# K projected first, v stored by token, the last weight turned one batch later

**Profiler page.** The page is one execution under the profiler, slowest core; times in us unless marked ns, Lnnn a source line. Parts: engine busy times, 40 slices in busy tenths (PEclk is TensorE's granted clock), DMA queues, the critical chain, the costliest instruction groups (busy, mean ns, idle before and its releaser), DMA issues.

```text
span 213.5 us, 4668 instructions
## 1 busy us (share of the span) xinstructions
PE 194.3 (91%) x1985; PEld 162.9 (76%) x1985; DVE 147.0 (69%) x211; ACT 86.8 (41%) x158; POOL 20.8 (10%) x45
## 2 busy tenths in 40 slices
PE   2999969909999999999989999999989999999990
PEld 1888747707877799887768898878768997789890
DVE  0525899992899869345997784538997698864133
ACT  3447987325542264135721532256322631024100
POOL 8022020000011000101101000110110001120011
PEclk9999999975999999999999999999999999999999
DMA  6999934400211520011131600103114010011011
GB/s 191 341 249 360 301 69 128 88 0 0 52 28 28 106 94 3 0 49 57 45 49 28 174 0 0 52 2 98 30 25 80 23 41 12 0 52 49 0 49 49
DMA packets 12900, 16.03 MB, mean 75 GB/s; under 512 B 5576, under 2 KB 6864, under 8 KB 12880
## 3 DMA queue, kind: packets, MB, share of 16 engines
q1 hardware_dynamic: 11392, 13.12, 24.2%
q10 hardware_dynamic: 1488, 2.62, 3.7%
HBM read 9.44 MB, written 2.10 MB: 54 GB/s over the span
## 4 chain that ended last, share of the span: by engine, by line
PE 64%; DVE 18%; ACT 6%; DMA 5%; issue 2%; SPq 2%; POOL 1%; DVEq 0%; POOLq 0%; ACTq 0%
PE ps_lin L725 13%; PE ps_lin L726 12%; PE ps_lin L727 12%; PE ps_att L792 5%; PE ps_turn L725 4%; PE ps_turn L727 4%; PE ps_turn L726 4%; PE ps_att L804 4%; DVE k_T L503 4%; DMA probs<-in_L_attn_wq_dram 3%; DMA k_diag<-k_T 2%; DVE w_lo L479 2%; DVE q_T L503 2%; PE ps_turn L816 2%; SPq L182 2%
## 5 line engine op out<-in xcount | busy, mean ns | idle before, releaser
L725 PE MATMUL ps_lin<-w_hi,feat_hi 128*128 128x512 f32 (+1 forms) x96 | 40.0, 417 | 5.5 <-ACT ps_lin L343 5.5
L726 PE MATMUL ps_lin<-w_lo,feat_hi 128*128 128x512 f32 (+1 forms) x96 | 38.6, 402 | 0.0
L727 PE MATMUL ps_lin<-w_hi,feat_lo 128*128 128x512 f32 (+1 forms) x96 | 38.2, 398 | 0.0
L725 PEld LDWEIGHTS ps_lin<-w_hi,feat_hi 128*128 128x128 f32 x96 | 18.8, 196 | 11.0 <-issue 7.0
L727 PEld LDWEIGHTS ps_lin<-w_hi,feat_lo 128*128 128x128 f32 x96 | 18.6, 194 | 4.4
L726 PEld LDWEIGHTS ps_lin<-w_lo,feat_hi 128*128 128x128 f32 x96 | 18.8, 196 | 3.5
L503 DVE STREAM_TRANSPOSE q_T<-qk_tok 128x1024 f32<-128x1024 f32 x8 | 16.2, 2022 | 7.1 <-ACT qk_tok L336 7.1
L255 POOL TENSOR_TENSOR var_eps<-moments,eps 128x1 f32<-128x1 f32 x16 | 3.2, 203 | 168.8 <-DVE moments L541 164.1
L725 PE MATMUL ps_turn<-feat_hi,down_hi 128*128 128x256 f32 x64 | 18.4, 288 | 0.0
L336 ACT COPY qk_tok<-ps_lin 128x512 f32<-128x512 f32 x16 | 9.3, 583 | 21.3 <-PE ps_lin L727 21.3
L726 PE MATMUL ps_turn<-feat_lo,down_hi 128*128 128x256 f32 x64 | 17.9, 280 | 0.0
(11 more groups left out here) (104 smaller groups left out, 384.0 us busy)
## 6 DMA issues: line engine op xcount, KB each, us to landing
k_diag<-k_T SPq DMA_DIRECT2D x32, 64.0 KB, 2.4
out_dram<-tok SPq DMA_DIRECT2D x7, 256.0 KB, 2.0
v_diag<-v_T SPq DMA_DIRECT2D x26, 64.0 KB, 2.0
x_in<-_attn_hidden_states_dram SPq DMA_DIRECT2D x3, 512.0 KB, 3.8
probs<-in_L_attn_wq_dram SPq DMA_DIRECT2D x2, 512.0 KB, 5.2
probs_T<-in_L_attn_wk_dram SPq DMA_DIRECT2D x1, 1024.0 KB, 8.3
v_diag<-in_L_attn_wv_dram SPq DMA_DIRECT2D x1, 1024.0 KB, 12.5
probs<-in_L_ffn_lora_down_dram SPq DMA_DIRECT2D x4, 256.0 KB, 11.7
```

Of the source, the lines that this page charges most:

```text
L725: nc.tensor.matmul(out, left[0], right[0], start=first, stop=False, skip_group_check=seeded)
L726: nc.tensor.matmul(out, left[0], right[1], start=False, stop=False, skip_group_check=seeded)
L727: return nc.tensor.matmul(out, left[1], right[0], start=False, stop=last, skip_group_check=seeded)
```

**Starting point.**

| | us |
|---|---|
| time, median of 3 (lowest to highest) | 216.51 (214.26 to 216.82) |
| time of the profiled execution | 215.29 |
| its span | 213.5 |
| TensorE matmul busy (share of the span) | 194.3 (91%) |
| VectorE busy | 147.0 (69%) |
| ScalarE busy | 86.8 (41%) |
| GpSimd busy | 20.8 (10%) |

**Computes.**

```
q, k, v = x@wq.T+bq, x@wk.T+bk, x@wv.T+bv                 # each to (B, S, 32 heads, 16)
probs   = softmax(einsum("bshd,bstd->bsht", q, k) / 4)
x1      = layernorm(x + einsum("bsht,bstd->bshd", probs, v).reshape(B, S, 512))
coeffs  = softmax(einsum("bk,ek->be", x1.mean(1) @ w_gate.T, lora_keys) / sqrt(128))
h       = einsum("bsi,eir->bser", x1, lora_down)
out     = layernorm(x1 + x1 @ w_org.T + einsum("be,bser,ero->bso", coeffs, h, lora_up))
```

**Patch.** k is projected before q, in the prologue and in each loop step, and bias adds and placements follow. The weights come in column blocks of 512-byte rows, all from SyncE, into buffers of their own that share memory with the split weights (each piece is overwritten by its high part or its rest). w_org is no longer turned in the prologue but in step 1, between that step's projections and scores; the split of lora_up moves to step 1 too, and that of lora_down is halved. The x tile that the residual needs is loaded again by a DMA, no longer copied by ScalarE. The bias seeds of batch 1's k come ahead of the second softmax's exponentials. q's squares are written as runs along the token and read by the scores' weight loads at a stride of 32 elements; v is stored by token with its column of ones, so the context reads it in runs of 17. TensorE multiplies a tile of zeros six times before x is there. Cut to its core:

```diff
+        with nc.sbuf_tensor("w_raw", [P, 4, C, D], F32) as w_raw_home, \
+                nc.sbuf_tensor("down_raw", [P, C, E * R], F32) as down_raw_home, \
+                nc.sbuf_tensor("up_raw", [P, M, D], F32) as up_raw_home:
+            w_raw = [w_raw_home[:, w] for w in range(4)]
+            down_raw, up_raw = down_raw_home[:], up_raw_home[:]
         w_hi = sb("w_hi", [P, 4, C, D], F32R)
+        down_lo = sb("down_lo", [P, C, E * R], F32R)
+        up_lo = sb("up_lo", [P, M, D], F32R)
...
+        q_T = sb("q_T", [P, U, H, J])
         k_T = sb("k_T", [P, U, J, H])
-        v_T = sb("v_T", [P, U, HD, J])
+        v_T = sb("v_T", [P, U, J, DA])
         k_diag = sb("k_diag", [P, NQ, J, H])
-        v_diag = sb("v_diag", [P, NQ, DA, J])
+        v_diag = sb("v_diag", [P, NQ, J, DA])
         probs = sb("probs", [P, U, J, H])
         probs_T = sb("probs_T", [P, U, J, H])
...
-        w_raw = [t.rearrange("p (c i) -> p c i", c=C)
...
-            def load_rows(target, weight, cols, loaded):
-                sp.dma_start(target[:, :, cols], weight[:, cols].rearrange("(c p) i -> p c i", p=P))\
...
+                for c in range(C):
+                    sp.dma_start(w_raw[w][:, c, :].rearrange("p (o i) -> p o i", o=C),
+                                 weight[:, c * P:(c + 1) * P].rearrange("(o p) i -> p o i", p=P))\
...
+            def load_pre1(b):
...
+                wait_if_any(sp, x1_made, at(b, U, 0))
+                sp.dma_start(pre1, x[b].rearrange("(u p) i -> p u i", p=P)).then_inc(pre1_loaded, 16)
...
+                sp.dma_start(bias[:, n, :], v.partition_broadcast(P)).then_inc(bias_loaded[n], 16)
             sp.dma_start(x_in[:, 0, :], x[0, 0:P]).then_inc(x0_loaded, 16)
-            load_rows(w_raw[0], wq, slice(0, D // 2), wq_first_loaded)
-            load_rows(w_raw[0], wq, slice(D // 2, D), wq_rest_loaded)
+            load_weight(1, wk)
             sp.dma_start(x_in[:, 1, :], x[0, P:]).then_inc(x_loaded, 16)
...
-            load_rows(w_raw[1], wk, slice(0, D), w_loaded[1])
...
-            load_rows(w_raw[2], wv, slice(0, D), w_loaded[2])
...
+            load_weight(0, wq)
+            load_bias(1, bk)
+            load_bias(0, bq)
+            load_weight(2, wv)
...
-            sp.wait_ge(w_turned, C)
+            sp.wait_ge(k_diag_zero, 1)
+            place_k(0, 0, qk_place(0, 1))
+            sp.wait_ge(x_turned, U)
+            sp.dma_start(x_in[:], x[1].rearrange("(u p) i -> p u i", p=P)).then_inc(x_loaded, 16)
             for c in range(C):
                 sp.dma_start(down_raw[:, c, :].rearrange("p (e r) -> p e r", e=E),
                              lora_down[:, c * P:(c + 1) * P, :].rearrange("e p r -> p e r")).then_inc(down_loaded, 16)
-            sp.wait_ge(k_diag_zero, 1)
-            place_k(0, 0, qk_place(0, 0, 1))
-            sp.wait_ge(x_turned, U)
-            sp.wait_ge(x_kept, 1)
-            sp.dma_start(x_in[:], x[1].rearrange("(u p) i -> p u i", p=P)).then_inc(x_loaded, 16)
-            place_k(1, 1, qk_place(0, 1, 1))
+            place_k(1, 1, qk_place(1, 1))
+            load_weight(3, w_org)
+            load_pre1(0)
             sp.wait_ge(v_diag_zero, 1)
+            sp.wait_ge(ones_placed, 1)
             place_v(0, 0, 1)
...
             def step(b):
                 place_v(1, at(b - 1, U, 1), at(b, U, 0), range(NQ // 2))
-                place_k(0, at(b, U, 0), at(b, 2 * U, 2))
-                place_k(1, at(b, U, 1), at(b, 2 * U, 4))
+                place_k(0, at(b, U, 0), at(b, 2 * U, qk_place(0, 1)))
+                if b == 1:
+                    sp.dma_start(up_raw, lora_up.rearrange("e r o -> (e r) o").rearrange("(m p) o -> p m o", p=P))\
+                        .then_inc(up_loaded, 16)
+                place_k(1, at(b, U, 1), at(b, 2 * U, qk_place(1, 1)))
                 if b < B - 1:
...
+                load_pre1(b)
...
+            nc.gpsimd.memset(v_T[:, :, :, HD], 1.0).then_inc(ones_placed, 1)
...
+            nc.gpsimd.memset(v_diag[:], 0.0).then_inc(v_diag_zero, 1)
...
-            pool.wait_ge(w_turned, 3 * C)
-            nc.gpsimd.memset(v_diag[:], 0.0).then_inc(v_diag_zero, 1)
...
+            def seed_k(b, u):
+                act.wait_ge(v_turned, at(b - 1, U, u + 1))
...
+            def org_high(c):
+                act.wait_ge(org_turned, c + 1)
+                nc.scalar.copy(w_hi[:, 3, c, :], ps_turn[:, c % 2, :]).then_inc(org_hi_made, 1)
             def step(b):
-                seed_first_qk(b, 0)
-                x_hi_for_v(b)
-                seed_first_qk(b, 1)
+                if b > 1:
+                    seed_k(b, 0)
+                    x_for_v(b, 0)
+                    seed_k(b, 1)
+                keep(b, 0, 1)
+                seed_qk(b, 0, 0)
...
+                keep(b, 1, 1)
+                seed_qk(b, 1, 0)
+                if b == 1:
+                    org_high(0)
+                    org_high(1)
...
-                keep(b, 0, 1)
-                seed_qk(b, 1, 1)
+                seed_v(b, 0)
                 keep(b, 1, 0)
-                seed_v(b, 0)
-                keep(b, 1, 1)
                 seed_v(b, 1)
-                keep_x(b)
+                if b == 1:
+                    org_high(2)
+                    org_high(3)
+                    act.wait_ge(up_loaded, 16)
+                    up_high(0)
...
             act.wait_ge(pads_ready, 1)
+            keep(0, 0, 1)
+            act.wait_ge(bias_loaded[0], 16)
+            seed_qk(0, 0, 0)
+            weights_high(4, 5)
...
             weights_high(9, 10)
-            keep(0, 1, 1)
+            x_for_v(0, 0)
+            keep(0, 1, 0)
             seed_v(0, 1)
...
             act.wait_ge(down_loaded, 16 * C)
...
                 x_high(1, u)
+            seed_k(1, 0)
+            x_for_v(1, 0)
+            seed_k(1, 1)
+            down_high(1)
             exponentials(0, 1)
...
-                nc.vector.transpose((q_T, k_T)[w][:, u].rearrange("p j h -> p h j"), squares).then_inc(qk_turned, 1)
+                target = k_T[:, u].rearrange("p j h -> p h j") if w else q_T[:, u]
+                nc.vector.transpose(target, squares).then_inc(qk_turned, 1)
...
+                nc.vector.transpose(v_T[:, u, :, 0:HD].rearrange("p t d -> p d t"), ps_lin[:, u, :].rearrange("p (t d) -> p d t", d=HD))\
                     .then_inc(v_turned, 1)
...
                                                    ALU.mult, ALU.subtract).then_inc(h_lo_made, 1)
+            def org_low(c):
+                dve.wait_ge(org_hi_made, c + 1)
...
             def step(b, before_last_low=None):
+                turn_k(b, 0)
+                add_attention(b - 1, 0)
+                turn_k(b, 1)
+                normalise_x1(b - 1, 0)
                 turn_q(b, 0)
-                add_attention(b - 1, 0)
-                turn_k(b, 0)
+                if b == 1:
+                    org_low(0)
+                    org_low(1)
+                add_attention(b - 1, 1)
                 turn_q(b, 1)
-                normalise_x1(b - 1, 0)
-                add_attention(b - 1, 1)
-                turn_k(b, 1)
                 normalise_x1(b - 1, 1)
+                if b == 1:
+                    org_low(2)
+                    org_low(3)
+                shift_scores(b, 0)
                 turn_v(b, 0)
-                shift_scores(b, 0)
                 turn_v(b, 1)
                 clear_gate(1, v_turned, at(b, U, U))
...
+                if b == 1:
+                    up_low(1)
                 h_low(b - 1, 0)
                 turn_probs(b, 1)
                 if before_last_low:
                     before_last_low()
                 h_low(b - 1, 1)
...
             weights_low(0, 1, 2, 3)
             x_low(0, 1)
-            weights_low(4, 5, 6, 7)
+            weights_low(4, 5)
+            turn_heads(0, 0, 1)
+            weights_low(6, 7)
+            weights_low(8)
+            turn_heads(0, 1, 1)
+            weights_low(9, 10)
             turn_heads(0, 0, 0)
-            weights_low(8)
-            turn_heads(0, 1, 0)
-            weights_low(9, 10)
-            turn_heads(0, 0, 1)
             dve.wait_ge(keys_turned, 1)
             nc.vector.tensor_copy(keys_T[:], ps_turn[:, 0, 0:E]).then_inc(keys_kept, 1)
-            weights_low(11, 12, 13, 14, 15)
-            turn_heads(0, 1, 1)
-            dve.wait_ge(down_hi_made, 1)
-            nc.vector.tensor_tensor(down_lo[:], down_raw, down_hi[:].bitcast(F32), ALU.subtract)\
-                .then_inc(down_lo_made, 1)
-            dve.wait_ge(v_diag_zero, 1)
-            for c in range(NQ):
...
             dve.wait_ge(gate_made, 1)
             nc.vector.tensor_copy(gate[:], ps_turn[:, 1, 0:C * E].rearrange("p (c e) -> p c e", c=C))\
                 .then_inc(gate_kept, 1)
-            dve.wait_ge(down_lo_made, 1)
             shift_scores(0, 0)
-            dve.wait_ge(up_hi_made, 1)
-            up_low(0)
+            down_low(0)
+            turn_v(0, 0, first=True)
+            turn_probs(0, 0)
```

(182 more changed lines are left out.)

54 lines of the change are left out of this document (26 added, 28 removed).

**After the run.** New time over old: 0.9248, so faster.

The changed kernel takes 199.49 us in the median (198.4 to 199.99, four runs) beside 215.57 us before: a ratio of 0.9248, 95% interval 0.9169 to 0.9326. The profiled execution of the changed kernel was the fastest of its four (198.4 us), so a span beside it may look about 1 us too long.

What follows compares the result with a forecast made beforehand. TensorE was taken as nearly saturated in the loop (91% over the whole span), with gaps in the prologue; -5.0 - 2.0 - 2.0 + 1.0 = -8.0 took 216.5 to 208.5 us, 203 to 213 eight times in ten.

Steps and rivals of the forecast that it cites:

- The wait of 5.5 us for the bias seed: Prologue, before batch 1's first projection: TensorE's wait for ScalarE's seed behind the second exponentials mostly goes, -5.0 us.
- the half clock behind it: After that gap, some ten matmuls take 0.43 us where 0.24 is usual; about -2.0 us if no long gap is left.
- The wait of w_org's turns for VectorE: Prologue: TensorE's 2.1 us wait for VectorE's subtraction goes as the turns move to step 1, -2.0 us.
- The turns themselves: w_org's turns, 2.5 us of TensorE, are moved from the prologue to step 1, not removed: 0.
- New waits in step 1: Step 1: org's and lora_up's splits add VectorE work there; +1.0 us charged for new waits.
- Zeros and smaller load rows: TensorE's earlier start on zeros counted as -0.5 us, the smaller DMA rows of the weights as +0.5.
- I let the two cancel: Loop: context reading v in runs (16.6 us over all) set against scores loading q at a stride (13.6 us of loads).
- The strongest other side: Scores' strided q load costs +6.8 us and w_org's late turns hold step 1 by 3 us: 218 us; slower had 0.05.
- The splits moved to step 1: Org's and lora_up's splits add VectorE work to step 1, claimed off TensorE's path if the order holds.

**Why the prediction was wrong.**

The forecast was 208.5 us with 203 to 213 as its range. The kernel took 199.5. The direction was right, the gain of 16 us twice the forecast. The step that failed let two new layouts cancel: reading v in runs gave TensorE 7.3 us back, and loading q at a stride cost its scores 0.5.

The main cause of the measured outcome has two halves. Ahead of the first context (the small matmuls of the probabilities with v) of batch 1's loop step (step 1 below) the kernel is 13.1 us shorter. There TensorE's idle time up to batch 1's first product fell from 12.9 us of 48.1 to 2.3 of 37.0. With only ScalarE's bias seeds for batch 1 put back behind the second softmax's exponentials, a 5.1 us wait and half clock behind it came back and the span was 6.8 us longer. From that first context on, the context's matmuls fell from 2.08 to 1.17 us per tile because they read v in runs of 17 elements and no longer at a step of 32 elements, and projecting k first made this count: in the kernel before, v by token alone slowed the kernel by 1.4%, with k first it was 2.8% faster, and with q in runs as well 3.2%. That last run was 7.3 us shorter from the first context on; the changed kernel, which also turns and splits w_org there, was 3.8 us shorter.

Point by point, in spans:

- *The wait of 5.5 us for the bias seed, counted at -5.0, and the half clock behind it at -2.0.* Right: the wait is gone, and the first product of batch 1 takes 3.0 us in place of 5.0. The granted clock over that product was 0.56 behind the 5.5 us wait, near the lower of its two levels (1.2 of 2.4 GHz), and 1.00 without it. The Trainium skill's "TensorE: Matmul & The Clock Gate", Part 1, says that activity releases the throttle and that it comes back after idling. This case's trace agrees.
- *The wait of w_org's turns for VectorE, 2.1 us counted at -2.0.* Right; it is in no row of the profile after. The turns themselves, counted at 0 as moved, took 2.5 us in the prologue and take 2.1 in step 1.
- *New waits in step 1, +1.0.* TensorE idles 1.7 us in step 1, as VectorE is busy there for 39.6 of 46.7 us; the term was a little small. With v's layout alone undone, step 1 had no gap and was as long (46.5 us): in this one step v's new layout gained nothing.
- *Zeros and smaller load rows, nothing in sum.* The first product starts at 8.44 in place of 10.24 us, and about 1 us of the prologue's gain is left over for this after the terms above. No run separates the two, and waits for the first weight's load differ by as much between profiled executions (0.7 to 1.1 us in three of them, none in the changed kernel's).
- *"I let the two cancel"*: the shorter reads of v against the strided weight loads of q. This is the step that failed, by 7 us. The context gave back 7.3 us of TensorE time, the scores took 0.5. With v's layout alone undone in the changed kernel, the span rose by 6.1 us, 4.5 of them behind the first context. The price could have been read in advance: in the kernel before, 64 context matmuls of 68 columns took 2.08 us (recorded with 295 ns each), and 64 score matmuls of 128 columns, which read k in runs, 1.95 us (274 ns). Something other than columns set the context's pace; the edit in both directions shows that it was the operand at a step of 128 bytes.
- *The strongest other side: q's strided weight load costs half as much again, +6.8 us.* The load's record did just that, from 110 to 164 ns, but the scores of a tile went only from 1.95 to 2.01 us, since the loads overlap: 512 records of 164 ns are 84 us and lie within 14.4 us. The record of an overlapped instruction is no price.
- *The splits moved to step 1 lie off TensorE's path if the order holds.* Only in part: in that step VectorE sets the pace, and there its work has a price. q's runs make a turn of q 0.8 us cheaper on VectorE, a gain that the prediction did not count. With q's layout alone undone the span rose by 6.6 us: 2.9 in step 1 and 1.7 behind it, with new waits of TensorE for VectorE, and 2.1 ahead of it, 1.1 of which are a wait for a weight's load that q's layout does not touch. On the old prologue, without w_org's work in step 1, q's layout moved the span by only 1.3 us.

Terms that measured as said (-5.5, -2.0, -2.1), the turns (-0.4), the new waits (+1.7), the start (-1.0) and the layouts (-7.3 + 0.5) sum to -16.1 of the 16.9 us of span. The terms are not independent, as step 1 and q's layout show.

**What to carry to other kernels.**

A shorter stage on a saturated engine pays only as far as the next operand is there: look how long the next transfer has landed before it is used, and move the producer first (k ahead of q here) together with the saving. Compare matmul groups of one kernel by time per column; one that is slow for its columns may be reading its operand badly, as the context did at a step of 128 bytes, and a layout may fix it. An engine at 70% of the span can be at its limit in one stage, as VectorE was here with 39.6 us of 46.7, so judge it there.

**What the runs showed of the hardware.**

- A float32 operand that the matmul itself reads (the moving operand, v here), at a step of 128 bytes: 64 matmuls of 68 columns took 2.08 us; in runs of 68 bytes 1.17 us, in both directions of the edit. The Trainium skill's "SBUF — State Buffer", Door 1: The DMA port swizzle, says that SBUF has lines of 16 bytes and that each access which crosses to a new line pays. The moving reads agree, with 2.08 against 1.17 us.
- The records of weight loads at the same step lengthened too, from 110 to 164 ns, but 64 scores with their loads took only 0.06 us more of 2 us, as the loads overlap (512 records of 164 ns lie within 14.4 us).
- VectorE's 32 x 32 transposes took longer where they wrote at a step: 1,024 elements per partition took 2.04 us at a step of 128 bytes and 1.24 us in runs; 512 elements from PSUM took 1.10 us at a step of 68 bytes and 0.71 in runs.
- Waits of 2.0 to 2.6 us in the middle of saturated work were followed by a granted clock of 0.56 and 0.63 over the next 3.9 us in two steps, and of 1.00 in the third; the scores took 3.49, 2.75 and 1.95 us.
